# Second attention: another order of turns, and three of GpSimd's six operations per head pair moved to VectorE

### What is the reference?

```python
def rotate_half(x):
    x1, x2 = x[..., ::2], x[..., 1::2]
    return jnp.stack((-x2, x1), axis=-1).reshape(x.shape)
def apply_rope(t):
    return t * cos + rotate_half(t) * sin

q, k, v = jnp.split(rms_norm(x, norm_weight) @ w_qkv.T, 3, axis=-1)   # then split into heads
q, k = apply_rope(q), apply_rope(k)
k, v = jnp.concatenate([pm, k], axis=2), jnp.concatenate([pm, v], axis=2)
scores = jnp.einsum('bhid,bhjd->bhij', q, k) * dim_head ** -0.5
scores = jnp.where(causal, scores, jnp.finfo(scores.dtype).min)
out = jnp.einsum('bhij,bhjd->bhid', jax.nn.softmax(scores, axis=-1), v)
return out.transpose(0, 2, 1, 3).reshape(b, n, heads * dim_head) @ w_out.T
```

### What does the change do?

The tables of turns get new values. VectorE now multiplies the keys by the sine and makes both rotary sums (`sine_k`, `roped`); GpSimd keeps the multiplication of the queries by the sine and the two low parts of the keys. The second maximum's transposition stands in turn 13, ahead of the last product with the values, where it stood behind the projection of the values. The sums of the second half stand at the end of the pair's body, where they stood in turn 0 of the next one.

```diff
     SCORES_AT = {3: [(0, 0)], 4: [(0, 1), (0, 2)], 5: [(0, 3)], 6: [(0, 4)], 7: [(0, 5)],
-                 8: [(1, 0)], 9: [(1, 1)], 10: [(1, 2)], 11: [(1, 3)], 12: [(1, 4)], 13: [(1, 5)]}
-    LOW_AT = {1: 0, 5: 1}
+                 8: [(1, 0)], 9: [(1, 1), (1, 2)], 10: [(1, 3)], 11: [(1, 4)], 12: [(1, 5)]}
+    LOW_AT = {0: 0, 6: 1}
     QK_AT = {1: 0, 2: 1}
-    TURN_AT = 10
-    SUMS_AT, NORM_AT, OUT_AT = (7, 0), (8, 1), (9, 3)
-    STACKS_AT = {-1: [(0, 0), (0, 1)], 0: [(0, 2)], 1: [(0, 3)], 2: [(1, 0)], 3: [(1, 1)], 4: [(1, 2)], 5: [(1, 3)]}
+    TURN_AT = (10, 13)
+    SUMS_AT, NORM_AT, OUT_AT = 7, (9, 0), (11, 2)
+    STACKS_AT = {-1: [(0, 0), (0, 1)], 0: [(1, 1)], 1: [(0, 2)], 2: [(1, 0)], 3: [(1, 2)], 4: [(0, 3)], 5: [(1, 3)]}
+    STACK_NO = {piece: k + 1 for k, piece in enumerate(x for m in sorted(STACKS_AT) for x in STACKS_AT[m])}
+    SIN_AT, ROPE_AT = 6, (7, 13)
...
# TensorE
-                    if past is not None and m == SUMS_AT[1]:
-                        sums(past, 1)
...
+                    if n is not None and m in TURN_AT:
+                        max_turn(n, TURN_AT.index(m))
                     for h in range(2):
                         if before is not None and m >= 2:
                             pv(before, 1 - p, h, m - 2, uses[m - 2, h])
-                    if n is not None and m == TURN_AT:
-                        max_turn(n, 0)
                 if ahead is not None:
                     proj_v(ahead, 1 - p)
-                if n is not None:
-                    max_turn(n, 1)
-                else:
+                if before is not None:
                     sums(before, 1)
...
# ScalarE
-                    if past is not None and m == SUMS_AT[1]:
-                        reciprocals(past, 1)
...
                 if n is not None:
                     max_rows(n, 1)
-                else:
+                if before is not None:
                     reciprocals(before, 1)
...
# VectorE
+            def sine_k(n, use):
+                dve.wait_ge(sa_free, use + 1)
+                nc.vector.tensor_tensor(sh[1][:], sh[1][:], rope[:, 1, :], ALU.mult).then_inc(sin_k_done, 1)
+
+            def roped(n, t):
+                if t == 0:
+                    dve.wait_ge(sin_done, n + 1)
+                else:
+                    dve.wait_ge(sin_k_done, n + 1)
+                    wait_if(dve, kl_done, n * 2)
+                wait_if(dve, stack_done, n * 8)
+                nc.vector.tensor_tensor(qk32[t][:], t1[t][:], sh[t][:], ALU.add).then_inc(rope_done, 1)
...
                     if ahead is not None and m in QK_AT:
-                        rotate(ahead, QK_AT[m])
+                        k_use = rotate(ahead, QK_AT[m])
+                    if ahead is not None and m == SIN_AT:
+                        sine_k(ahead, k_use)
+                    if ahead is not None and m in ROPE_AT:
+                        roped(ahead, ROPE_AT.index(m))
...
# GpSimd
-            def turn_half(n, t):
+            def sine_q(n):
                 use, _ = sar.next()
                 wait_if(pool, kl_done, n * 2)
                 pool.wait_ge(sa_free, use + 1)
-                nc.gpsimd.tensor_tensor(sh[t][:], sh[t][:], rope[:, 1, :], ALU.mult).then_inc(sin_done, 1)
-                if t == 0:
-                    wait_if(pool, ql_done, n * 2)
-                wait_if(pool, stack_done, n * 8)
-                pool.wait_ge(sin_done, n * 2 + t + 1)
-                nc.gpsimd.tensor_tensor(qk32[t][:], t1[t][:], sh[t][:], ALU.add).then_inc(rope_done, 1)
+                nc.gpsimd.tensor_tensor(sh[0][:], sh[0][:], rope[:, 1, :], ALU.mult).then_inc(sin_done, 1)
```

More of the change, by code:

```diff
@@ L879, in attention1 @@
         max_done = sem("max_done")
+        sin_k_done = sem("sin_k_done")
         with nc.Block() as prep:
@@ L984, in body @@
                         st.next(), st.next()
-                    if second(before) is not None and m == SUMS_AT[1]:
+                    if before is not None and m == SUMS_AT:
                         st.next()
-                    if before is not None and m == SUMS_AT[0]:
-                        st.next()
-                    if m == TURN_AT:
+                    if m == TURN_AT[0]:
                         row_out(0, p)
@@ L993, in body @@
                 row_out(1, p)
+                if before is not None:
+                    st.next()
             for p in range(2):
@@ L1034, in scores @@
                 if u == 0:
-                    pe.wait_ge(stack_done, n * 8 + 4 * h + 4)
+                    pe.wait_ge(stack_done, n * 8 + max(STACK_NO[h, part] for part in range(3)))
                     pe.wait_ge(ql_done, n * 2 + h + 1)
@@ L1063, in scores_t @@
                 if m == 0:
+                    pe.wait_ge(stack_done, n * 8 + 8)
                     pe.wait_ge(kl_done, n * 2 + h + 1)
@@ L1137, in body @@
                             pv(before, 1 - p, h, m - 2, uses[m - 2, h])
-                    if n is not None and m == TURN_AT:
-                        max_turn(n, 0)
                 if ahead is not None:
                     proj_v(ahead, 1 - p)
-                if n is not None:
-                    max_turn(n, 1)
-                else:
+                if before is not None:
                     sums(before, 1)
+                if n is None:
                     proj_out(before, 1)
@@ L1206, in body @@
             def body(n, p, before, ahead):
-                past = second(before)
                 for m in range(-1, NB):
@@ L1218, in body @@
                             stacks(n, p, h, part)
-                    if n is not None and m == TURN_AT:
+                    if n is not None and m == TURN_AT[0]:
                         max_rows(n, 0)
@@ L1237, in rotate @@
             def rotate(n, t):
-                s, _ = full()
-                wait_if(dve, rope_done, n * 2 + t - 1)
+                s, use = full()
                 nc.vector.tensor_tensor(t1[t][:], s[:], rope[:, 0, :], ALU.mult)
                 nc.vector.stream_shuffle(sh[t][:], s[:], swap).then_inc(sa_free, 1)
+                return use
+            def sine_k(n, use):
[9 more added lines that the diff above has]
+                nc.vector.tensor_tensor(qk32[t][:], t1[t][:], sh[t][:], ALU.add).then_inc(rope_done, 1)
             def q_low(n, p, h):
                 R, O = rows(h), other(h)
-                dve.wait_ge(stack_done, n * 8 + 4 * h + 1)
+                dve.wait_ge(stack_done, n * 8 + STACK_NO[h, 0])
                 nc.vector.tensor_tensor(q1[p][h][O, :], qk32[0][R, :], q1[p][h][R, :].bitcast(F32),
@@ L1305, in body @@
                                 uses[m, h] = st.next()[0]
-                        if past is not None and m == SUMS_AT[1]:
-                            st.next()
-                        if m == SUMS_AT[0]:
+                        if m == SUMS_AT:
                             st.next()
@@ L1337, in _ @@
             for t in range(2):
-                rotate(0, t)
+                k_use = rotate(0, t)
+            sine_k(0, k_use)
+            for t in range(2):
+                roped(0, t)
             values(0, 0)
@@ L1360, in low_k @@
                     R = rows(h)
-                    pool.wait_ge(stack_done, n * 8 + 4 * h + 2)
+                    pool.wait_ge(stack_done, n * 8 + STACK_NO[h, 1])
                     wait_if(pool, kl_done, n * 2 + h)
@@ L1377, in body @@
                 if ahead is not None:
-                    for t in range(2):
-                        turn_half(ahead, t)
+                    sine_q(ahead)
+                    skip(1)
                 if n is not None:
@@ L1387, in body @@
                     skip(1)
-            for t in range(2):
-                turn_half(0, t)
+            sine_q(0)
+            sar.next()
             sar.next()
```

### What did one profiled run look like?

One profiled execution on the slowest core, in us unless ns is written; L12 is line 12 of the kernel. 1 busy time (PEld: TensorE's weight loads), 2 busy tenths in 40 slices (PEclk: granted clock), 3 DMA queues, 4 the chain that ended last, 5 costly groups with the idle time before them and its releaser, 6 DMA issues. The chain is left out here.

```text
span 3131.6 us, 47866 instructions
## 1 busy us (share of the span) xinstructions
PE 2703.9 (86%) x14848; PEld 1511.7 (48%) x14848; DVE 2217.7 (71%) x3850; ACT 1628.2 (52%) x2716; POOL 628.4 (20%) x607
## 2 busy tenths in 40 slices
PE   4888888887855888999989999899898997999998
PEld 2111111115533455555555555555555556888888
DVE  6999999996656777878778787787877852332222
ACT  2899999995311344444444445444444443444443
POOL 0000000003322432323323233232232300000000
PEclk7899999998888799999999999999999998999999
DMA  5311111100001000000000000000000001000000
GB/s 158 74 31 31 30 30 30 30 0 2 7 8 39 19 10 19 9 19 19 9 19 9 19 19 9 19 9 19 19 9 19 10 1 61 5 8 5 5 4 8
DMA packets 37994, 66.49 MB, mean 21 GB/s; under 512 B 4958, under 2 KB 22503, under 8 KB 37387
## 3 DMA queue, kind: packets, MB, share of 16 engines
q1 hardware_dynamic: 37898, 65.24, 7.4%
HBM read 37.70 MB, written 10.49 MB: 15 GB/s over the span
## 5 line engine op out<-in xcount | busy, mean ns | idle before, releaser
L357 DVE TENSOR_REDUCE s_neg_max<-s_scores 128x1 f32<-128x1024 f32 x512 | 598.9, 1214 | 42.0 <-PE s_scores L298 34.5
L382 ACT ACTIVATE s_exps<-s_scores,s_neg_max 128x1024 f32<-128x1024 f32 x512 | 568.4, 1112 | 64.7 <-DVE s_neg_max L357 62.1
L1296 DVE TENSOR_TENSOR s_exp_sum<-s_exp_sum,s_exps 128x512 f32<-128x512 f32 (+4 forms) x768 | 520.4, 721 | 18.2 <-PE s_outT L1092 15.8
L1187 ACT ACTIVATE s_exps<-s_scoresT 128x512 f32<-128x512 f32 (+3 forms) x640 | 285.6, 470 | 453.9 <-PE s_scoresT L1072 165.3
L1255 DVE TENSOR_REDUCE s_max<-s_scores 128x1 f32<-128x132 f32 (+7 forms) x512 | 371.3, 754 | 66.5 <-PE s_scores L1046 59.8
L1071 PE MATMUL s_scoresT<-s_q,s_kHH 128*128 128x512 f32 (+3 forms) x768 | 340.2, 443 | 60.3 <-DMA s_q<-s_max_rows 54.0
L298 PE MATMUL s_scores<-s_q_stack,s_k_stack 96*128 96x512 bf16 x1024 | 317.5, 397 | 85.5 <-ACT s_exps L382 49.7
L1539 ACT ACTIVATE s_hT<-s_ps_h,s_b 128x512 f32<-128x512 f32 x288 | 193.1, 688 | 226.3 <-PE s_ps_h L1472 225.4
L312 PE MATMUL s_post_acc<-s_exps,s_v_scaled 128*32 128x512 f32 x2048 | 279.8, 620 | 22.5 <-ACT post L372 21.8
L1071 PEld LDWEIGHTS s_scoresT<-s_q,s_kHH 128*128 128x128 f32 x768 | 152.5, 199 | 292.8 <-issue 203.1
L1092 PE MATMUL s_outT<-s_exps,s_v 128*64 128x512 f32 (+3 forms) x1280 | 290.8, 490 | 0.0
(11 more groups left out here) (195 smaller groups left out, 4195.1 us busy)
## 6 DMA issues: line engine op xcount, KB each, us to landing
s_h_batch<-hT SPq DMA_DIRECT2D x32, 512.0 KB, 3.3
s_q_stack<-q_parts SPq DMA_DIRECT2D x48, 192.0 KB
s_k_stack<-k_parts SPq DMA_DIRECT2D x48, 192.0 KB
s_w<-qkv_wT SPq DMA_DIRECT2D x32, 192.0 KB, 2.4
k_parts<-s_qk_parts SPq DMA_DIRECT2D x40, 128.0 KB, 2.4
q_parts<-s_qk_parts SPq DMA_DIRECT2D x24, 128.0 KB, 2.4
s_w<-w1T SPq DMA_DIRECT2D x1, 2304.0 KB, 8.8
s_w<-w2T SPq DMA_DIRECT2D x1, 2304.0 KB
```

What stands on the lines that cost most here:

```text
L357: nc.vector.tensor_reduce(nm[:, u % RING, h:h + 1], ps[n % RING][:], AX, ALU.max, negate=True).then_inc(max_ready, 1)
L382: nc.scalar.activation(e[:, u % RING, h, :], ps[n % RING][:], ACT.Exp, bias=nm[:, u % RING, h:h + 1], accum_out=den[:, u % RING, h:h + 1]) ...
L1187: nc.scalar.activation(out[:, 0:n_q], stp[r][:, 0:n_q], ACT.Exp, scale=SCALE).then_inc(st_free, 1)
L1296: nc.vector.tensor_tensor(esum[h][c][:, to], esum[h][c][:, to], e[h][RANK[m] % EB][:, of], ALU.add).then_inc(add_done, 1)
```

### How long did it take before?

| | |
|---|---|
| median of 3 runs | 3131.2 us (3129.73 to 3140.07) |
| profiled execution, its own time | 3133.38 us |
| its span | 3131.6 us |
| TensorE busy over the span | 2703.9 us (86%) |
| VectorE busy | 2217.7 us (71%) |
| ScalarE busy | 1628.2 us (52%) |
| GpSimd busy | 628.4 us (20%) |
| 1600 to 1800 us: TensorE, VectorE, ScalarE, GpSimd busy | 181.78, 160.71, 90.72, 64.11 us |
| granted TensorE clock, 1600 to 1800 us | 0.97 of full speed |

### What was expected?

TensorE was taken to bound the second attention's 32 head pairs. Waits of 4.4 us out less 3.9 us in win 0.5 us a pair, 16 us, raised to 21 us for smoother turns: 3110 us, range 3060 to 3155.

### Faster or slower?

Run time went down by 2.2%.

The changed kernel takes 3061.13 us (median of 4 runs, 3058.29 to 3064.86) against 3130.47 us (4 runs, 3128.91 to 3140.07): a ratio of 0.9778 with a 95% interval of 0.9761 to 0.9795. It is faster by about 69 us.

The account below looks back on a forecast made before the run.

Parts of the forecast that it names:

- The waits that go: TensorE in each pair: 1.8 us for the maxima's DMA, 1.4 for the normalised output, 1.2 for the maxima; 4.4 together.
- The waits that come: TensorE in each pair: 1.1 us for the last maximum in turn 13, 2.8 us at the pair's end; 3.9 together.
- ScalarE's chain: At the pair's end, after the sums: logarithm, exponential, two high parts, then the first exponential; 3.9 us.
- TensorE's two score blocks: At the pair's end, TensorE's only work to fill ScalarE's chain before it lacks a free buffer: 1.1 us.
- The sum: Per pair, 4.4 us of waits removed less 3.9 us added: 0.5 us won, 16 us in all.
- smoother turns: In the pairs, a little extra gain that took the forecast from 16 us to 21 us.
- the relief of VectorE: In each pair, less GpSimd work stops stretching VectorE's adds; both VectorE waits go, three added operations cost 3.8 us.
- The way to the other side: In each pair, VectorE's added operations delay its maxima; 2.6 us of waits stay, 2.1 us longer, 3198 us; slower: 0.28.

Follow-up runs that it names:

- the move alone: Kernel before with only three operations (sine of the keys, both rotary sums) moved from GpSimd to VectorE, old order kept: 3077.39 us, ratio 0.9838.
- the order alone: Changed kernel with all six rotary and low-part operations left on GpSimd, so only the order of turns is new: 3166.56 us, ratio 1.0133.

### Why the forecast had the side right and the size wrong

The forecast was 3110 us, 21 us faster, within a range of 3060 to 3155 us; the kernel took 3061.13 us, at the very edge, 69 us faster. The main cause of the outcome is that GpSimd no longer works beside VectorE's adds of 512 columns, which fell from 1079 to 683 ns on average: with only the three operations moved, and the old order kept, the kernel took 3077.39 us, some 52 us less than before. With those three operations left on GpSimd but cut to 8 columns it took 3072.78 us, and with the three moved and spare work of the same shape given to GpSimd in their place 3300.25 us.

**The waits that go: right.** TensorE's three waits, for the DMA of the maxima, the normalised output and the maxima, were put at 4.4 us of each pair. They measured 4.5 us before and 0.1 us after.

**The waits that come: right in kind, too large.** Forecast were 1.1 us for the last maximum and 2.8 us for the first exponential behind logarithm, exponential and two high parts, 3.9 us together. They measured 1.02 and 2.23 us, 3.25 us together. ScalarE's chain was near right (3.7 us); TensorE's two score blocks fill 1.5 us of it, not 1.1. With the sums alone put back into the next pair's first turn the changed kernel took 2993.69 us: this wait costs some 65 us, about as much as the whole change wins.

**The sum: here it failed.** It was a balance of idle time, 4.4 less 3.9 or 0.5 us a pair, with 5 us in all guessed for smoother turns. Idle time gave 1.18 us a pair (4.54 to 3.36), for the most part because the wait for the first exponential is shorter than its term in the sum. Two terms were not worked out at all:

- TensorE's busy time fell by 0.98 us a pair. About 0.67 us of that is the clock: matrix products ran at 1.2 GHz for 3.84 us of each pair before and for 2.50 us after, and half of that time is lost. The remaining 0.3 us weren't traced to a cause.
- The first pair's row maxima come 10.6 us earlier. With the move alone they came 7.6 us earlier, with the three operations cut to 8 columns 5.6 us, with the order alone 2.4 us. For that pair GpSimd's four rotary operations stood in series ahead of everything; this reading of the start wasn't tried by itself.

Over 31 pairs that is, by estimate, 37 us of idle and 30 us of busy time, and with the 10.6 us of the start near the 75 us between the two spans.

**Which part does what: half right.** The forecast gave the relief of VectorE both of its waits as one thing. The runs part them. The adds of 512 columns ran beside the rotary work. With GpSimd's three operations cut to 8 columns, and nothing else changed, these adds took 686 ns and the wait for the normalised output went from 1.44 to 0.01 us; with the move alone it went to 0.08 us. The adds of 260 columns ran beside the second low part of the keys and the sine of the queries, and the maxima stand behind them: with the move alone they stayed at 1290 ns and the wait at 1.39 us, while the new order, by itself, brought them to 421 ns. That the wait for the maxima hangs on these adds is read from the trace; no run changed them alone.

The order takes out the waits for the DMA and the maxima, 3.28 us, and puts in 3.25 us, so it added only a little on top of the move (a ratio of 0.9778 against 0.9838). Most of what it puts in is the place of the sums: with these put back, the rest of the order won 84 us on top of the move. Without the move the kernel was slower than before, at 3166.56 us, though it was idle for less (4.23 against 4.54 us a pair). It ran at 1.2 GHz for 7.60 us of each pair. In the new order the move is therefore worth 105 us, and most of that is clock: of 3.39 us a pair, 2.52 are busy time. What kept the clock low with the order alone stays open.

**The way to the other side: not so.** The three operations were feared to delay VectorE's maxima, so that both of its waits stay. VectorE as a whole is busy for 75 us less than before. In the old order one of the two waits, for the maxima, did stay, but with the three operations all but left out it stayed too (1.27 us), and the kernel gained nothing that can be measured over the move.

### What carries over to other kernels?

Before pricing an instruction by its mean, look whether its times stand in the order of its sizes; where a small one takes longer than a large one, look at what ran beside it. Give GpSimd its work in turns in which VectorE reads PSUM, and count an operation taken from GpSimd by what it frees on VectorE as well as by what it adds. A reordering should be summed twice, for waits taken out and for waits put in, and each group of moved steps tried by itself: here one of them, the sums, cost some 65 us, half of the 135 us that all the rest won.

### What did the runs show of the hardware?

Two adds of 512 columns between SBUF tensors took 1.28 us undisturbed, 4.03 us beside GpSimd's rotary work and 5.62 us beside three operations of GpSimd in one stretch. The stretch doesn't go by the size of what is held up: in the kernel before, a maximum of two SBUF tensors of 2 columns took 1.08 us beside GpSimd and 0.16 us otherwise. Reductions of 772 columns from PSUM took 950 ns beside GpSimd and 962 ns otherwise.

TensorE's clock fell to 1.2 GHz in the pairs of the changed kernel, where no wait of it was longer than 2.3 us. The granted clock after the wait of 2.23 us at a pair's start in the changed kernel (start and end us, length, busy us of TensorE, its weight loads, VectorE, ScalarE and GpSimd, each with its operations, then granted clock, DMA share, GB/s):

```profile
1823.00:1827.00 4.00, 1.87 (x8) 0.79 (x6) 2.03 (x3) 3.55 (x6) 0.13 (x1) 1.00 0.00 0
...
1828.00:1829.00 1.00, 1.00 (x5) 0.45 (x4) 0.00 (x0) 0.97 (x2) 1.00 (x1) 0.62 0.00 0
1829.00:1830.00 1.00, 1.00 (x3) 0.48 (x2) 0.00 (x0) 0.97 (x3) 0.81 (x3) 0.50 0.00 0
...
1832.00:1833.00 1.00, 1.00 (x6) 0.64 (x6) 1.00 (x3) 0.75 (x2) 0.57 (x1) 1.00 0.00 0
```

Four products of the projection took 3.60 us there, against 1.94 us at the full clock, so this pair lost 1.7 us to the clock beside the wait's own length. But the time at the lower clock can't be put down to that wait alone. With the sums put back the wait was gone and no other in the 24 pairs was longer than 1.0 us, and yet TensorE ran at 1.2 GHz for 2.56 us a pair, against 2.50. And with the order alone, whose idle time was no longer than before, twice as much of the busy time fell to the lower clock. What decides when the clock falls stays open.
